# Deep attention and FFN: another order of the operations on each engine

### Which function is being tuned?

```python
HEADS, DIM_HEAD, WINDOW, DEPTH = 16, 64, 32, 6
def attn_layer(x, Wqkv, qs, ksc, Wo):
    q, k, v = jnp.split(x @ Wqkv, 3, -1)
    q, k, v = (sh(q), sh(k), sh(v))                 # 16 heads of 64
    q = l2norm(q) * qs
    k = l2norm(k) * ksc
    q = q * cos * scale + rotate_half(q) * sin * scale
    k = k * cos * inv + rotate_half(k) * sin * inv
    out = local_attention(q, k, v)                  # windows of 32, each sees itself and the one before
    return out.transpose(0, 2, 1, 3).reshape(b, n, INNER) @ Wo

def ffn_layer(x, g, bln, W1, b1, W2, b2):
    xn = (x - mu) / jnp.sqrt(var + 1e-05) * g + bln
    a, gate = jnp.split(xn @ W1 + b1, 2, -1)
    return a * jax.nn.gelu(gate, approximate=False) @ W2 + b2

for i in range(DEPTH):
    x = attn_layer(shift_tokens(x), Wqkv[i], q_scale[i], k_scale[i], Wo[i]) + x
    x = ffn_layer(shift_tokens(x), ln_g[i], ln_b[i], W1[i], b1[i], W2[i], b2[i]) + x
```

### What was edited?

The tables of steps get other numbers, so each engine does the same operations in another order; the counts with which TensorE waits for the shared PSUM tile of transposes follow from the tables. In the FFN, the front of the next group moves: its first transposes go ahead of the group's first third (TensorE, ScalarE), its statistics from the second to the first third and its normalisation from the last to the second (VectorE), and the transposes back and the affine step go behind the whole of the three thirds with their preparations.

```diff
-PROJ_STEPS = (-15, -14, -13, -12, -11, -9, -8, -7, -6, 5, 6, 13, 14)
+PROJ_STEPS = (-15, -14, -13, -12, -11, -10, -9, -8, -7, 3, 5, 10, 11)
-TURN_STEPS = (4, 5, 7, 9, 12, 13, 14, 15)
+TURN_STEPS = (3, 4, 7, 9, 10, 11, 14, 15)
-LAST_STEP = 29
+LAST_STEP = 30
-SINE_STEPS = (-11, -9, -5, -3)
-REDUCE_STEPS = (-11, -9, -5, -3)
-COSINE_STEPS = (-9, -7, -3, -1)
-ADD_STEPS = (-9, -7, -3, -1)
-NEWTON_STEP = -2
-SCALE_STEPS = (0, 2, 4, 6)
-SCORE_STEPS = (0, 8)
-HIGHEST_STEPS = (4, 12)
-EXP_STEPS = (5, 13)
-TOTAL_STEPS = (7, 15)
-NORM_STEPS = (9, 17)
-FLIP_STEPS = (10, 18)
-MIX_STEPS = (14, 22)
-DRAIN_STEPS = (16, 24)
-OUT_STEPS = (27, 28)
+SINE_STEPS = (-6, -2, -1, 2)
+REDUCE_STEPS = (-13, -10, -7, -4)
+COSINE_STEPS = (-5, -4, 1, 5)
+ADD_STEPS = (-5, -4, 1, 5)
+NEWTON_STEP = -3
+SCALE_STEPS = (3, 5, 6, 12)
+SCORE_STEPS = (0, 5)
+HIGHEST_STEPS = (3, 10)
+EXP_STEPS = (6, 10)
+TOTAL_STEPS = (9, 12)
+NORM_STEPS = (15, 18)
+FLIP_STEPS = (10, 17)
+MIX_STEPS = (14, 18)
+DRAIN_STEPS = (16, 19)
+OUT_STEPS = (26, 27)
+ADD_ATTN_STEP = 30
...
+FRAME = sorted(range(PROJ), key=lambda slot: (PROJ_STEPS[slot] + (STEPS if slot < 9 else 0), slot >= 9))
+def slot_place(slot, head=False, tail=False):
+    if slot < 9:
+        return slot if head else FRAME.index(slot)
+    return slot - 9 if tail else FRAME.index(slot)
...
+def turns_ahead(h):
+    return len([step for step in TURN_STEPS if step < h])
+def flips_ahead(h):
+    steps = [FLIP_STEPS[o] + jj for o in range(2) for jj in range(2)]
+    return len([f for f in steps if f < STEPS or f - STEPS <= h]) + len([f for f in steps if f <= h])
...
-                    pe.wait_ge(p_kept, count(4 * n - 4 + (0 if slot < 4 else 2)))
+                    pe.wait_ge(p_kept, count(4 * n - 8 + flips_ahead(step)))
...
-                pe.wait_ge(turn_kept, count((n + 1) * TURN + (0 if tail else 4 if o == 0 else TURN)))
+                pe.wait_ge(turn_kept, count((n + (1 if over or step < STEPS else 2)) * TURN
+                                            + (turns_ahead(step % STEPS) if later else 0)))
...
             def f_in(m):
+                pe.wait_ge(f_xnT, count(m))
                 pe.wait_ge(f_staged, count(m + 1))
...
             def feed(l, g, front, ahead):
                 m = 8 * l + g
+                if front:
+                    f_in(m + 1)
                 for t in range(3):
                     f_hidden(m, t)
-                    if front:
-                        (f_in, f_return, f_norm)[t](m + 1)
+                    if front and t == 0:
+                        f_return(m + 1)
                     if ahead:
                         for step in beside_feed(g, t):
                             prepare(l + 1, step)
+                if front:
+                    f_norm(m + 1)
                 f_output(m)
...
+                if front:
+                    f_shift(m + 1)
                 for t in range(3):
                     f_gelus(m, t)
-                    if front and t == 0:
-                        f_shift(m + 1)
-                    if front and t == 2:
-                        f_affine(m + 1)
                     if ahead:
                         for step in beside_feed(g, t):
                             prepare(l + 1, step)
+                if front:
+                    f_affine(m + 1)
...
                     f_gated(m, t)
+                    if front and t == 0:
+                        f_stat(m + 1)
                     if front and t == 1:
-                        f_stat(m + 1)
-                    if front and t == 2:
                         f_normal(m + 1)
```

More of the change, by code:

```diff
@@ L1053 @@
 FIRST_STEP = -16
-LAST_STEP = 29
+LAST_STEP = 30
 STAGE_STEP = -16
-SINE_STEPS = (-11, -9, -5, -3)
-REDUCE_STEPS = (-11, -9, -5, -3)
-COSINE_STEPS = (-9, -7, -3, -1)
-ADD_STEPS = (-9, -7, -3, -1)
-NEWTON_STEP = -2
-SCALE_STEPS = (0, 2, 4, 6)
-SCORE_STEPS = (0, 8)
-HIGHEST_STEPS = (4, 12)
-EXP_STEPS = (5, 13)
-TOTAL_STEPS = (7, 15)
-NORM_STEPS = (9, 17)
-FLIP_STEPS = (10, 18)
-MIX_STEPS = (14, 22)
-DRAIN_STEPS = (16, 24)
-OUT_STEPS = (27, 28)
+SINE_STEPS = (-6, -2, -1, 2)
[14 more added lines that the diff above has]
+ADD_ATTN_STEP = 30
 SPLIT_STEPS = (6, 8, 10)
 ROWS = 16
+FRAME = sorted(range(PROJ), key=lambda slot: (PROJ_STEPS[slot] + (STEPS if slot < 9 else 0), slot >= 9))
[3 more added lines that the diff above has]
+    return slot - 9 if tail else FRAME.index(slot)
 def slot_index(n, slot, head=False, tail=False):
     if slot < 9:
[L1079 to L1087, removed]
+        return n * PROJ + (slot if head else FRAME.index(slot) - 4)
+    return (n + 1) * PROJ - 4 + slot_place(slot, False, tail)
+def turns_ahead(h):
[3 more added lines that the diff above has]
+    return len([f for f in steps if f < STEPS or f - STEPS <= h]) + len([f for f in steps if f <= h])
 def slot_qkv(k, part):
@@ L1389, in scores, with turn_p @@
                     t.then_inc(scored, 1)
-            def turn_p(n, o, jj, tail):
+            def turn_p(n, o, jj, later, over):
                 N = 2 * n + o
+                step = FLIP_STEPS[o] + jj
                 if jj == 0:
@@ L1401, in turn_p, with mix @@
                 t.then_inc(p_turned, 1)
-            def mix(n, par, o, jj, first, tail):
+            def mix(n, par, o, jj, first):
                 N = 2 * n + o
@@ L1434, in out_product, with attend @@
                     t.then_inc(projected, 1)
-            def attend(n, par, step, first=False, tail=False):
+            def attend(n, par, step, first=False, later=False, over=False):
                 for o in range(2):
                     if 0 <= step - FLIP_STEPS[o] < 2:
-                        turn_p(n, o, step - FLIP_STEPS[o], tail)
+                        turn_p(n, o, step - FLIP_STEPS[o], later, over)
                     if 0 <= step - MIX_STEPS[o] < 2:
-                        mix(n, par, o, step - MIX_STEPS[o], first, tail)
+                        mix(n, par, o, step - MIX_STEPS[o], first)
                     if 0 <= step - SCORE_STEPS[o] < 4:
@@ L1450, in heads @@
                     if not first:
-                        attend(n - 1, 1 - par, h + STEPS)
-                    attend(n, par, h, first, ahead == 0)
+                        attend(n - 1, 1 - par, h + STEPS, False, ahead >= 1)
+                    attend(n, par, h, first, ahead >= 1)
                     if ahead >= 2:
@@ L1480, in attention @@
                 for step in range(STEPS, LAST_STEP + 1):
-                    attend(n + NSEQ - 1, 1, step, tail=True)
+                    attend(n + NSEQ - 1, 1, step, over=True)
             def f_in(m):
+                pe.wait_ge(f_xnT, count(m))
                 pe.wait_ge(f_staged, count(m + 1))
@@ L1833, in attend @@
                         totals(n, o)
-                if step == LAST_STEP:
+                if step == ADD_ATTN_STEP:
                     add_attn(n, l, s)
```

### What did one profiled run look like?

The page is one execution under the profiler, slowest core; times in us unless marked ns, Lnnn a source line. Parts: engine busy times, 40 slices in busy tenths (PEclk is TensorE's granted clock), DMA queues, the critical chain, the costliest instruction groups (busy, mean ns, idle before and its releaser), DMA issues. The chain is left out here.

```text
span 6134.2 us, 175865 instructions
## 1 busy us (share of the span) xinstructions
PE 4713.8 (77%) x70592; PEld 3658.9 (60%) x70592; DVE 4298.2 (70%) x6496; ACT 2838.3 (46%) x5349; POOL 3353.0 (55%) x1834
## 2 busy tenths in 40 slices
PE   4986999947887678885788866888668887678875
PEld 3664877745666456664566655666546665466664
DVE  4346999958886478873688836888358884588854
ACT  2552333315554355552455534555335554355542
POOL 0004666637775367762577725777347774367741
PEclk8897999968998789986899978999778997798887
DMA  1000000002222012220122211222102222022220
GB/s 29 0 0 19 1 0 0 0 32 57 54 54 65 4 45 54 54 62 20 38 57 56 56 28 31 54 54 54 41 18 54 54 54 55 7 52 53 54 60 22
DMA packets 151608, 229.83 MB, mean 37 GB/s; under 512 B 33038, under 2 KB 56460, under 8 KB 149900
## 3 DMA queue, kind: packets, MB, share of 16 engines
q1 hardware_dynamic: 150924, 219.36, 15.0%
HBM read 26.31 MB, written 4.19 MB: 5 GB/s over the span
## 5 line engine op out<-in xcount | busy, mean ns | idle before, releaser
L1993 POOL TENSOR_TENSOR spare<-raw,table 128x512 f32<-128x512 f32 x768 | 1318.7, 1743 | 296.5 <-ACT spare L1592 296.5
L2003 POOL TENSOR_TENSOR raw<-raw,rs 128x1024 f32<-128x1024 f32 x384 | 821.8, 2151 | 694.5 <-DVE rs L1782 694.5
L1761 DVE TENSOR_TENSOR raw<-raw,spare 128x1024 f32<-128x1024 f32 x384 | 795.8, 2072 | 13.2
L1754 DVE TENSOR_TENSOR raw<-raw,table 128x1024 f32<-128x1024 f32 x384 | 736.8, 1919 | 62.3 <-POOL spare L1993 57.8
L1400 PE MATMUL trn<-ident,E 128*128 128x128 f32 x1536 | 329.5, 353 | 475.2 <-POOL E L2031 353.7
L1804 DVE TENSOR_REDUCE mx<-sco 128x16 f32<-128x1024 f32 x192 | 235.1, 1225 | 533.9 <-PE sco L1385 533.8
L2031 POOL TENSOR_TENSOR E<-E,rden 128x1024 f32<-128x1024 f32 x192 | 447.3, 2330 | 258.2 <-DVE rden L1819 258.2
L1400 PEld LDWEIGHTS trn<-ident,E 128*128 128x128 f32 x1536 | 237.3, 182 | 550.2 <-issue 366.2
L1611 ACT ACTIVATE room<-trn 128x512 f32<-128x512 f32 x384 | 230.1, 599 | 580.5 <-PE trn L1400 580.1
L1366 PE MATMUL trn<-ident,raw 128*128 128x128 f32 x3072 | 484.7, 281 | 9.2 <-ACT kT L1600 3.8
L1748 DVE TENSOR_REDUCE ss<-spare 128x16 f32<-128x1024 f32 x384 | 464.1, 1209 | 16.5 <-ACT spare L1592 16.4
(11 more groups left out here) (220 smaller groups left out, 11388.7 us busy)
## 6 DMA issues: line engine op xcount, KB each, us to landing
Vw<-V SPq DMA_DIRECT2D x1344, 128.0 KB
Vw<-V SPq DMA_DIRECT2D x192, 64.0 KB
spare<-in_L_ffn_Wqkv SPq DMA_DIRECT2D x6, 1536.0 KB, 6.6
wo<-in_L_ffn_Wo SPq DMA_DIRECT2D x6, 512.0 KB, 3.9
X<-in_L_attn_x SPq DMA_DIRECT2D x16, 128.0 KB, 2.6
x_before_deep<-X SPq DMA_DIRECT2D x1, 2048.0 KB, 8.3
raw<-x_before_deep SPq DMA_DIRECT2D x1, 2048.0 KB, 8.0
out<-X SPq DMA_DIRECT2D x16, 128.0 KB, 2.0
```

The lines of the kernel that those rows point to most:

```text
L1754: dve.tensor_tensor(x, x, table[:, part, 0, k][:, None, :].to_broadcast([P, H, HD]), ALU.mult).then_inc(cos_part, 1)
L1761: dve.tensor_tensor(x, x, t2[:, part], ALU.add).then_inc(summed, 1)
L1993: pool.tensor_tensor(dst[:, :, a], src[:, :, 1 - a], table[:, part, 1, k, 32 * a:32 * a + 32][:, None, :].to_broadcast([P, H, 32]), ALU.mu ...
L2003: pool.tensor_tensor(x, x, rs[:, at:at + H][:, :, None].to_broadcast([P, H, HD]), ALU.mult).then_inc(rotated, 1)
```

### What were the times without the change?

| | before |
| --- | --- |
| time, median of 3 runs (lowest to highest) | 6133.31 us (6131.36 to 6148.67) |
| profiled execution: its time, its span | 6136.03 us, 6134.2 us |
| mean granted TensorE clock | 0.866 |
| busy: PE, DVE, ACT, POOL | 77%, 70%, 46%, 55% of the span |
| cosine product (L1754), add of the two halves (L1761), x384 each | mean 1919 and 2072 ns |
| sine products (L1993), x768; scaling (L2003), x384 | mean 1743 and 2151 ns |

### Did it help?

The edit saved 6.2% of the run time.

The changed kernel took 5762.28 us (median of 4 runs, 5744.67 to 5765.9) against 6133.83 us for the kernel before (four runs by now): ratio 0.9384, 95% interval 0.9359 to 0.9408, or about 371 us less. The profiled execution after spans 5742.9 us.

The account below looks back on a forecast made before the run. No engine was full; waits between engines and VectorE-GpSimd SBUF collisions were the close limits. From 6133 us, attention's 190 and the FFN's 160 and 10 gave 5773, said as 5790 us for returning waits, range 5590 to 6040.

Parts of the forecast that it names:

- The FFN term: FFN: 4 of TensorE's 4.9 us before the normalised block's transposes go, 160 us in 40 groups, 10 in the last layer.
- The attention term: Attention: earlier Newton's step and scores shorten each of 96 sequences by 2 us, 190 us in all.
- half of VectorE's 4.2 us a sequence: Attention: VectorE idles 4.2 us a sequence, mostly waiting for scores; perhaps half goes because scores start sooner.
- 2 us a sequence: Attention: net gain counted per sequence, allowing for GpSimd's work meeting VectorE's more densely; 190 us over 96 sequences.
- waits that come back: Whole kernel: parts of the gain may return as new waits, so 5790 us was said instead of the summed 5773.
- GpSimd's 7.5 us before its scaling: Attention: GpSimd waits 7.5 us a sequence for Newton's step; most should go as that step moves a frame ahead.
- The slower case that the forecast named: Attention: TensorE waits behind VectorE's maxima, collisions grow, 3 us more a sequence; FFN gains only 100 us: 6320 us; slower 0.09.

### Why was the prediction right, and where two errors met?

**The main cause.** The time fell from 6133.8 to 5762.3 us for two reasons. The FFN's front one third ahead, alone, took 160 us off (5971.5 us). The new tables account for the rest, about 210 us net. Over the six layers they made attention 345 us shorter (and other stretches longer, as told below). In the first 12 frames of the layers (a frame is the time from one sequence's result to the next's), which gave 221 us of it, what went is mostly a circle of waits: TensorE stood before operands that other engines had queued late, the next scores came late for that, and VectorE stood before the maxima. VectorE's wait for scores fell from 44.6 to 4.8 us in 380 us of the first layer (1520 to 1900 us). In that layer's first 12 frames, which went from 452.0 to 411.5 us, VectorE's idle time fell from 70.0 to 36.1 us, with its busy time nearly the same (382.0 and 375.4 us). The other 124 us came off the last three frames of each layer, and their cause is open: in the run of 6170.7 us below VectorE waited for scores as long as before, but the first layer's last three frames still took 65.1 us, against 85.8 before and 62.1 after.

**Two places in VectorE's and GpSimd's queues decide whether the new order holds.** With the softmax sums and the division of a sequence's second half put back behind Newton's step and the first scaling, the changed kernel took 5985.8 us, 224 us more. With the low part of the next block's input, which VectorE makes and TensorE's next projection needs, put back behind one cosine product and one add, it took 6170.7 us, 408 us more, which is slower than the kernel before. The 408 us are not waits alone: the 12 frames lengthened by 65.4 us, 37.8 of them VectorE's idle time and 27.7 its busy time, for its adds lasted 2101 ns in place of 1621. Nor was TensorE's clock the same: its mean in the 12 frames was 0.91 in the kernel before, 0.93 in the changed one and 0.87 and 0.85 with either place put back, and TensorE was busy for 386.0 and 382.7 us in place of 368.1. How much of the loss that is was not separated from the waits that it came with. Neither place is enough by itself in the old order: there the first alone cost 98 us, the second alone gave 53 us, and both together 68 us. The gain belongs to the order as a whole; which of the other moves it needs besides these two was not tried.

**The FFN term was right, and the tables took part of it back.** The forecast said that 4 of the 4.9 us that TensorE stood before the transposes of the normalised block would go, 160 us in 40 groups and 10 in the last layer. The front alone gave 160 us, and that wait fell from 28.3 to 1.5 us in an FFN. The 4.9 us were a mean of six waits, one of them 12.9 us; measured over the seven groups of the first FFN the gain was 3.5 us each. But the forecast took the two parts of the change as independent. The new tables also order the next layer's preparation beside the FFN, and there they cost: seven groups take 138.8 us with the old tables and 154.1 us with the new. Over the six layers the tables cost 79 us between the adds of the FFN and 32 us from there to the next layer's first add.

**The attention term was too small.** The forecast let half of VectorE's 4.2 us a sequence go, less something for collisions, and so counted 2 us a sequence, 190 us in all. In the 12 frames, of 49.9 us of waiting for scores 45.1 went; the frames shortened by 3.4 us each, and the ends of the layers by more than was counted at all (124 us). A sequence took 37.5 to 37.8 us in all but the first of these frames and not 36.2 as the forecast had it from the count of waits, which changes little. Over six layers attention became 345 us shorter. That 5790 us was only 28 us off is luck: two errors, attention too small by some 155 us and nothing lost beside and behind the FFN where the tables cost 111 (only 17 us were allowed for waits that come back), nearly cancelled.

**The wait on GpSimd went, but not its idle time.** The forecast said that most of GpSimd's 7.5 us before its scaling would go since Newton's step moves ahead of the frame. The wait for Newton's step did fall, from 94.3 to 30.5 us in 12 frames. But with the 28.9 us for squares GpSimd waited 123 us before, and it waited 122 us after, now mostly for the rotation's adds (51.6 and 34.0 us). It stood elsewhere, not less. What counted was which of its operations came before the wait: the division, which TensorE needs, now comes before the scaling, which nobody waits for yet.

**Collisions moved rather than grew.** The forecast took 2 us a sequence and not more because GpSimd's work would meet VectorE's more densely. The adds and the cosine products fell from 2102 and 1919 ns to 1621 and 1602 ns in the 12 frames, 38.3 us in all, but the first three operations of Newton's step, which took 0.20 to 0.23 us each before, rose to 858, 1196 and 1218 ns, because they now meet a division or a sine product of GpSimd; with the rest VectorE's busy time fell by 6.6 us. That a product waits a GpSimd operation out shows in the old trace: started 0.08 us behind a division of 1.91 us, it lasted 2.91 us, close to the 1.83 us that were left of the division and its own 1.22 us. The Trainium skill, "SBUF — State Buffer", section "SBUF: two separate sides", says that the port pair shared by the two engines is an exclusive lock held for the whole instruction, and names VectorE operations with two SBUF inputs among the takers, against a GpSimd operation that reads SBUF; this trace agrees.

**The slower case that the forecast named**, in which TensorE waits behind VectorE's maxima and the two engines collide more, did not come, but a slower kernel was not far: the low part two operations later is enough for one (6170.7 us), by TensorE's wait for that part, 71.0 us in 12 frames, and by longer adds.

### What carries over to other kernels?

When engines with in-order queues are interleaved by tables, look for the wait that starts a chain: for each idle stretch of the fullest engine, follow the producer back until an engine is found that holds a ready-to-run, wanted operation behind one that nobody wants yet. One place in a queue can be worth more than the whole gain (408 us here), and the same move can cost time in another order, so a repair of one wait is judged in the full order and by idle and busy time together. Parts of a change that share a schedule are not independent: the FFN's front gave 160 us alone, and the new tables took 79 us back between the FFN's adds.

### What did the runs show of the hardware that was not expected?

Operations with one input in SBUF lengthen beside GpSimd too: Newton's first two operations on 128x64 values went from 0.20 us to 0.86 and 1.20 us beside a division or a sine product, and the third, with two inputs, from 0.23 to 1.22 us. The reductions did not lengthen in any order (1207 to 1216 ns for the squares' sums in the nine kernels). GpSimd's own copy of a block went from 395 to 1396 ns in the new order.

At the end of each pass of the loop over two sequences TensorE stands 3.6 to 4.1 us with nothing named but issue, in the kernel before and after alike (five times in 380 us, 18.7 and 18.9 us together). After the change the frames mostly alternate between about 33.0 and 35.6 us; before they were equal (37.5 to 37.8 us, but for the first). The cause of this stand is open, and what it would be worth to take it away was not tried.
